# A graph layer on one core: node scores by VectorE dot products, adjacency sums issued a pair ahead, results evacuated in two halves, and the running sum of e on GpSimd

**Trace summary.** One profiled execution on the slowest core, in us unless ns is written; L12 is line 12 of the kernel. 1 busy time (PEld: TensorE's weight loads), 2 busy tenths in 40 slices (PEclk: granted clock), 3 DMA queues, 4 the chain that ended last, 5 costly groups with the idle time before them and its releaser, 6 DMA issues.

```text
span 259.3 us, 3602 instructions
## 1 busy us (share of the span) xinstructions
PE 220.1 (85%) x1248; PEld 180.1 (69%) x1248; DVE 165.4 (64%) x288; ACT 138.2 (53%) x250; POOL 50.2 (19%) x84
## 2 busy tenths in 40 slices
PE   0669797979996999999979999999799999963910
PEld 0658686767774787878767878787678788853910
DVE  0138156562777764887788777786887778625364
ACT  1164275366567539565766475755865655313230
POOL 2799950000000000111101110101010101101042
PEclk9999989997999999999999999999999999997775
DMA  5999522040314040405140504000000000001001
GB/s 151 377 369 354 187 56 106 4 162 0 96 69 162 0 162 3 162 0 185 26 160 14 170 20 174 11 20 0 1 23 21 0 23 0 20 0 40 4 20 61
DMA packets 15090, 22.13 MB, mean 85 GB/s; under 512 B 2016, under 2 KB 6752, under 8 KB 15072
## 3 DMA queue, kind: packets, MB, share of 16 engines
q1 hardware_dynamic: 13984, 21.89, 24.8%
q10 hardware_dynamic: 1088, 0.00, 0.2%
HBM read 19.80 MB, written 2.10 MB: 84 GB/s over the span
## 4 chain that ended last, share of the span: by engine, by line
PE 70%; issue 9%; ACT 8%; DVE 5%; POOL 3%; DMA 2%; SPq 0%; POOLq 0%; DVEq 0%; ACTq 0%
PE acc L296 23%; PE acc L310 18%; PE acc L316 9%; PE post_bank L335 6%; PE tp_bank L283 5%; ACT aq_t L437 3%; DMA x_sb<-in_x_dram 2%; ACT e_hi L444 2%; DVE den_parts L553 2%; PE post_bank L263 2%; ACT a_t L432 2%; POOL y L716 2%; PE post_bank L252 2%; PE post_bank L270 1%; DVE t_lo L566 1%
## 5 line engine op out<-in xcount | busy, mean ns | idle before, releaser
L530 DVE SCALAR_TENSOR_TENSOR e_t<-w_row,p_col,aq_t 128x512 f32<-128x512 f32 x64 | 49.1, 775 | 42.4 <-ACT aq_t L437 42.3
L296 PE MATMUL acc<-a_t,x_parts 128*128 128x512 f32 x256 | 71.2, 423 | 4.9 <-DVE t_lo L566 4.9
L310 PE MATMUL acc<-e_hi,x_parts 128*128 128x512 f32 x256 | 66.7, 402 | 0.0
L432 ACT ACTIVATE a_t<-tp_bank 128x512 fp32r<-128x512 bf16 x64 | 38.4, 600 | 44.6 <-PE tp_bank L283 44.6
L296 PEld LDWEIGHTS acc<-a_t,x_parts 128*128 128x128 f32 x256 | 48.6, 201 | 15.2 <-issue 3.0
L310 PEld LDWEIGHTS acc<-e_hi,x_parts 128*128 128x128 f32 x256 | 45.9, 189 | 8.5
L437 ACT ACTIVATE aq_t<-tp_bank,q_col 128x512 f32<-128x512 bf16 x64 | 44.1, 689 | 0.0
L538 DVE TENSOR_TENSOR e_lo<-e_t,e_hi 128x1024 fp32r<-128x1024 f32 x32 | 39.9, 1246 | 5.2 <-ACT e_hi L444 5.2
L716 POOL TENSOR_TENSOR y<-x_sb,mix 128x256 f32<-128x256 f32 x16 | 12.3, 766 | 133.5 <-ACT mix L471 133.5
L316 PE MATMUL acc<-e_lo,x_parts 128*128 128x512 f32 x128 | 34.2, 389 | 0.0
L444 ACT ACTIVATE e_hi<-e_t 128x1024 fp32r<-128x1024 f32 x32 | 34.1, 1065 | 0.0
(11 more groups left out here) (79 smaller groups left out, 176.5 us busy)
## 6 DMA issues: line engine op xcount, KB each, us to landing
raw<-in_adj_dram SPq DMA_DIRECT2D x16, 1024.0 KB, 5.2
x_sb<-in_x_dram SPq DMA_DIRECT2D x4, 512.0 KB, 10.7
out_dram<-y_out SPq DMA_DIRECT2D x16, 128.0 KB, 1.7
w_raw<-in_L_gnn_W_sa_dram SPq DMA_DIRECT2D x1, 256.0 KB, 3.0
early<-in_L_gnn_a_sa_dram SPq DMA_DIRECT2D x1, 256.0 KB, 4.7
w_raw<-in_L_gnn_W_gcnb_dram SPq DMA_DIRECT2D x1, 256.0 KB, 11.0
bias_bc<-in_L_gnn_b_gcnb_dram SPq DMA_DIRECT2D x1, 128.0 KB, 8.3
vecs<-in_L_gnn_Wa_dram ACTq DMA_DIRECT2D x1, 1.0 KB, 3.2
```

Source lines behind the costliest of these rows:

```text
L296: mm = nc.tensor.matmul(acc[A0 + h][:, :], x_parts[:, part, t, h * P:(h + 1) * P], a_t[:, u % A_SLOTS, :], start=(t == 0 and part == HI), ...
L310: nc.tensor.matmul(acc[E0 + h][:, :], x_parts[:, part, t, h * P:(h + 1) * P], e_hi[:, k % E_PAIRS, i, :], start=(t == 0 and part == HI), s ...
L432: nc.scalar.activation(a_t[:, u % A_SLOTS, :], adjT, ACT.Copy).then_inc(a_ready, 1)
L530: nc.vector.scalar_tensor_tensor(out=e_t[:, k % E_PAIRS, i, :], in0=w_row[:, c, :], scalar=p_col[:, u % T:u % T + 1], in1=aq_t[:, u % AQ_S ...
```

**Starting point.**

| | us |
|---|---|
| time, median of 3 runs (lowest to highest) | 262.55 (260.65 to 262.94) |
| the profiled execution: its own time | 261.21 |
| the profiled execution: its span | 259.3 |
| PE busy | 220.1 (85%) |
| VectorE (DVE) busy | 165.4 (64%) |
| ScalarE (ACT) busy | 138.2 (53%) |
| GpSimd (POOL) busy | 50.2 (19%) |
| making `e` on VectorE, 128x512, 64 times | 49.1, mean 775 ns |
| low part of `e` on VectorE, 128x1024, 32 times | 39.9, mean 1246 ns |
| running sum of `e` on VectorE, 128x1024, 28 times | 34.4 (29.3 + 5.1), mean 1219 and 1268 ns |
| the four dot products of 128x256 that VectorE has already | 1.5, mean 422 ns |
| transposes of `x` and score matmuls on PE | 14.6 (5.5 + 9.1) |

**Task.**

```python
h       = x @ W_sa
s_left  = h @ a_sa[0, :256];  s_right = h @ a_sa[0, 256:]
scores  = s_left[:, None] + s_right[None, :]
e       = where(adj != 0, exp(-leaky_relu(scores, 0.01)), 0)
x_a     = (e / (e.sum(1) + 1e-5)) @ h
x_b     = adj @ (x @ W_gcnb) + b_gcnb
attn_a  = sigmoid(concat(adj @ x, x) @ Wa.T + ba)      # attn_b likewise with Wb, bb
out     = layernorm(x + sigmoid(attn_a * x_a + attn_b * x_b))
```

**Change tried.**

- Scores: the vectors `W_sa @ a` are spread over all partitions by four transposes, and VectorE takes the dot product of each `x` block with them (32 dot products of 128x256), straight into columns. The gates' own share of `x` is 32 more dot products on VectorE, next to the block that needs them. The transposes of `x`, their copies on ScalarE and the score matmuls are gone.
- Order on TensorE: a pair's transposes share one PSUM bank, and go two pairs ahead; the adjacency products go one pair ahead of the `e` products. Sixteen transposes without use stand at the very start.
- A chunk's sums are evacuated in two halves, the adjacency banks one pair before the `e` banks, also at the end of the kernel, where the first half now stands ahead of the statistics of the last two blocks of the chunk before.
- The projections of a chunk's four blocks stand behind pairs 1, 2, 4 and 5 of the next chunk, not 1, 3, 5 and 7.
- The running sum of `e` runs on GpSimd. VectorE may write a slot of `e_t` again only when GpSimd has added it. GpSimd adds before it serves a block's residual in the same pair.
- The high part of the first four `x` blocks is made on ScalarE, and the row `a_sa` is loaded from ScalarE's queue.

The core of the diff:

```diff
...
 ROWS = 512
 RAW_SLOTS = 5
-LOOK = 4
-A_SLOTS = 8
+AHEAD = 2
+WARM_UP = 16
+A_SLOTS = 6
...
+        PROJECT_AT = (1, 2, 4, 5)
 
         def blocks_at(k):
 
             c, at = k // CPAIRS - 1, k % CPAIRS
-            return (c, at // 2) if 0 <= c < LAST and at % 2 == 1 else None
+            return (c, PROJECT_AT.index(at)) if 0 <= c < LAST and at in PROJECT_AT else None
...
+            def spread_vecs():
+                pe.wait_ge(vecs_ready, 2 * KH)
+                for side in range(2):
+                    for k in range(KH):
+                        mm = nc.tensor.transpose(post_bank[0][:, side * d + k * P:side * d + (k + 1) * P],
+                                                 vecs[:, k, side:side + 1].to_broadcast([P, P]), ident_f[:, :])
+                mm.then_inc(v_rows_in_psum, 1)
+
...
+            for _ in range(WARM_UP):
+                nc.tensor.transpose(post_bank[1][:, 0:P], ident_f[:, :], ident_f[:, :])
+            spread_vecs()
+            transpose_adj(0)
+            transpose_adj(1)
+            sum_adj_pair(0)
+            spread_s_left(0)
+            for k in range(PAIRS):
+                if k + AHEAD < PAIRS:
+                    transpose_adj(k + AHEAD)
+                if k + 1 < PAIRS:
+                    sum_adj_pair(k + 1)
                 sum_e(k)
...
+            act.wait_ge(x_loaded[0], 16)
+            nc.scalar.activation(x_parts[:, HI, 0:GROUP, :].rearrange("p t d -> p (t d)"),
+                                 x_sb[:, 0:GROUP, :].rearrange("p t d -> p (t d)"), ACT.Copy).then_inc(x_hi_ready, GROUP)
+            for k in range(PAIRS):
+                copy_adj(k)
+                if k in (0, 2, 4, 6):
...
+                scale_adj(k)
+                if k == 0:
...
+                if k >= CPAIRS and k % CPAIRS == 0:
+                    high_sums(k // CPAIRS - 1, A0)
+                if k:
                     high_e(k - 1)
-                if k in (1, 2, 4):
-                    copy_xT((0, 1, 2, 0, 3)[k])
-                c = (k - AHEAD + 1) // CPAIRS - 1
-                if (k - AHEAD + 1) % CPAIRS == 0 and 0 <= c < LAST:
-                    high_sums(c)
-            high_sums(LAST)
+                if k >= CPAIRS and k % CPAIRS == 1:
+                    high_sums(k // CPAIRS - 1, E0)
...
+            squash(LAST * BLOCKS - 2)
+            high_sums(LAST, A0)
+            squash(LAST * BLOCKS - 1)
+            high_sums(LAST, E0)
...
+            def dots(side, g):
+                if side == 0 and g == 0:
+                    dve.wait_ge(v_rows_in_psum, 1)
+                dve.wait_ge(x_loaded[g], 16)
+                for t in range(g * GROUP, (g + 1) * GROUP):
+                    if t >= GROUP:
+                        dve.wait_ge(dots_ready[side], t - GROUP + 1)
+                    nc.vector.tensor_tensor_reduce(out=products[:, t % GROUP, :], in0=x_sb[:, t, :],
+                                                   in1=post_bank[0][:, side * d:(side + 1) * d], scale=1.0,
+                                                   scalar=0.0, op0=ALU.mult, op1=ALU.add,
+                                                   accum_out=s_col[:, side, t:t + 1]).then_inc(dots_ready[side], 1)
...
+                    dve.wait_ge(den_added, pair_added(k - E_PAIRS))
...
+            def gate_dots(q):
+                if q == 0:
+                    dve.wait_ge(gate_rows_loaded, 16 * 2)
+                if q >= 2:
+                    dve.wait_ge(z_ready, q - 1)
+                for col in range(2):
+                    if q:
+                        dve.wait_ge(gate_dots_ready, 2 * (q - 1) + col + 1)
+                    nc.vector.tensor_tensor_reduce(out=gate_products[:, col, :], in0=x_sb[:, q, :],
+                                                   in1=gate_rows[:, col, :], scale=1.0, scalar=0.0, op0=ALU.mult,
+                                                   op1=ALU.add, accum_out=gate_x[:, q % 2, col:col + 1]
+                                                   ).then_inc(gate_dots_ready, 1)
+
...
+            dots(0, 0)
+            dots(1, 0)
+            for k in range(PAIRS):
+                edge_weights(2 * k)
+                edge_weights(2 * k + 1)
+                if k in (0, 2, 4):
+                    dots(1, k // 2 + 1)
+                if k in (1, 3, 5):
+                    dots(0, k // 2 + 1)
+                if k >= CPAIRS and k % CPAIRS == 0:
+                    low_sums(k // CPAIRS - 1, A0)
+                if k:
                     low_e(k - 1)
-                if k < PAIRS:
-                    add_to_den(k)
-                    if k % CPAIRS == CPAIRS - 1:
-                        join_den(k // CPAIRS)
-                c = (k - AHEAD + 1) // CPAIRS - 1
-                if (k - AHEAD + 1) % CPAIRS == 0 and 0 <= c < LAST:
-                    low_sums(c)
-                at = blocks_at(k - AHEAD) if k >= AHEAD else None
+                if k >= CPAIRS and k % CPAIRS == 1:
+                    low_sums(k // CPAIRS - 1, E0)
+                at = blocks_at(k - AHEAD - 2)
+                if at is not None:
+                    statistics(at[0] * BLOCKS + at[1])
+                    normalise(at[0] * BLOCKS + at[1])
+                at = blocks_at(k - AHEAD)
                 if at is not None:
                     if at[1] == 0:
                         over_den(at[0])
+                    gate_dots(at[0] * BLOCKS + at[1])
                     gate_sums(*at)
-                at = blocks_at(k - AHEAD - 1) if k >= AHEAD + 1 else None
+                at = blocks_at(k - AHEAD - 1)
                 if at is not None:
                     mix_block(*at)
-                at = blocks_at(k - AHEAD - 2) if k >= AHEAD + 2 else None
-                if at is not None:
-                    statistics(at[0] * BLOCKS + at[1])
-                    normalise(at[0] * BLOCKS + at[1])
-            low_sums(LAST)
+            mix_block(LAST - 1, BLOCKS - 1)
+            low_e(PAIRS - 1)
+            low_sums(LAST, A0)
+            for q in (LAST * BLOCKS - 2, LAST * BLOCKS - 1):
+                statistics(q)
+                normalise(q)
+            gate_dots(LAST * BLOCKS)
+            gate_dots(LAST * BLOCKS + 1)
+            low_sums(LAST, E0)
...
-                    nc.gpsimd.tensor_copy(x_parts[:, HI, t, :], x_sb[:, t, :]).then_inc(x_hi_ready, 1)
+                if g:
+                    pool.wait_ge(x_loaded[g], 16)
+                    for t in range(g * GROUP, (g + 1) * GROUP):
+                        nc.gpsimd.tensor_copy(x_parts[:, HI, t, :], x_sb[:, t, :]).then_inc(x_hi_ready, 1)
...
+            def residual(q):
...
+            for k in range(PAIRS):
+                add_to_den(k)
+                if k % CPAIRS == CPAIRS - 1:
+                    join_den(k // CPAIRS)
+                at = blocks_at(k - AHEAD - 2)
+                if at is not None:
+                    residual(at[0] * BLOCKS + at[1])
+            for q in range(LAST * BLOCKS - 2, T):
+                residual(q)
...
```

More of the change, by code:

```diff
@@ L83, in build @@
         w_parts = sb("w_parts", [P, 2, 2, KH, GC], F32R)
[L84 to L88, removed]
+        vecs = sb("vecs", [P, KH, 2], F32)
+        a_bc = early[:, 0:2 * d]
+        products = early[:, 2 * d:6 * d].rearrange("p (i d) -> p i d", d=d)
+        gate_rows = sb("gate_rows", [P, 2, d], F32)
+        gate_products = sb("gate_products", [P, 2, d], F32)
+        gate_x = sb("gate_x", [P, 2, 2], F32)
+        s_col = sb("s_col", [P, 2, T], F32)
+        s_clip = sb("s_clip", [P, 2, T], F32)
         p_col = sb("p_col", [P, T], F32)
@@ L134, in build @@
         vecs_ready = sem("vecs_ready")
+        v_rows_in_psum = sem("v_rows_in_psum")
         x_hi_ready = sem("x_hi_ready")
         x_lo_ready = sem("x_lo_ready")
[L137 to L140, removed]
+        dots_ready = [sem("left_dots_ready"), sem("right_dots_ready")]
+        clip_ready = [sem("left_clip_ready"), sem("right_clip_ready")]
+        gate_rows_loaded = sem("gate_rows_loaded")
+        gate_dots_ready = sem("gate_dots_ready")
         exps_ready = sem("exps_ready")
+        u_col_ready = sem("u_col_ready")
         u_ready = sem("u_ready")
@@ L198, in build, with pair_added, adj_t @@
         DEN_AT = 300
+        def pair_added(k):
+            return k // CPAIRS * (CPAIRS - 1) + max(k % CPAIRS, 1)
+        def adj_t(u):
+            return tp_bank[u // 2 % 2][:, :].bitcast(BF16)[:, u % 2 * ROWS:(u % 2 + 1) * ROWS]
         block = ctx.enter_context(nc.Block())
@@ L217, in _ @@
             sp.dma_start(w_raw[:, TO_G, :, 0:d], w_gcnb.rearrange("(k p) n -> p k n", p=P)).then_inc(w_gcnb_loaded, 16)
+            for col, row in ((0, wa), (1, wb)):
+                sp.dma_start(w_raw[:, TO_G, :, d + col:d + col + 1], row[0:1, 0:d].rearrange("a (k p) -> p k a", p=P),
+                             allow_slow_non_contiguous=True).then_inc(gate_w_loaded, 16)
+                sp.dma_start(gate_rows[:, col, :], row[0, d:2 * d].partition_broadcast(P)).then_inc(gate_rows_loaded, 16)
```

(165 more changed lines are left out.)

50 lines of the change are left out of this document (14 added, 36 removed).

**Forecast.** The prediction took TensorE to set the pace in the middle, with gains at the two ends: 262.6 - 16 (start) - 5 (end) + 6 (middle) = about 247 us, range 237 to 261; faster 0.84, within 1% 0.07, slower 0.09.

**After the run.** Run time went up by 12.4%.

The changed kernel takes 294.44 us (median of 4 runs, 292.67 to 294.84), the kernel before 261.60 us beside it: a ratio of 1.124, 95% interval 1.116 to 1.133. It is slower by 32.8 us. The profiled execution took 294.50 us, its span is 292.7.

A forecast was written before the change was run, and what follows sets the result against it.

The forecast's parts named there:

- its work there does not change, so I look for the gain at the two ends: Middle of the kernel: TensorE sets the pace at 50.2 us a chunk, its work unchanged, so gains come at start and end.
- The middle by VectorE's throughput, 6 us: Middle: VectorE loses 34.4 us of adds, gets about 27 of dot products, may need 52 a chunk; 2 lost in each of three.
- Contention between GpSimd and VectorE: Middle: both slow each other when streaming; making e takes 1.09 us against mean 0.775, GpSimd's four adds 4.58 instead of 2.78.
- The other side: Middle: shared slowing and residuals' wait make VectorE the limit at 60 us a chunk, costing 30, about 271 us; slower 0.09.
- The start, 16 us: First chunk: round trips go, GpSimd's setup (about 36 us) then holds it; second chunk begins at about 68 instead of 83.69.
- The end, 5 us: Kernel end: TensorE waits 6.4 us for the first evacuated sums; evacuating the adjacency half first saves an estimated 5 us.
- The three terms of the forecast: Whole kernel: start gains about 16 us, end gains 5, middle loses 6.

**Why the prediction was wrong.**

The forecast was 247 us (237 to 261) and faster; it is 294.44 us, slower by 12.4%.

**The main cause.** VectorE's mix of a block, which reads the result of the block's second projection out of PSUM, stands too late in VectorE's program order. The next block's second projection writes the same single PSUM bank, so TensorE waits for the mix: 27.6 us in six waits of up to 5.7 us, two in each of three chunks, where a block stands behind the pair right after another's. With nothing changed but the mix put ahead of the low part, the statistics and the gate dot products, these waits fell to 0.8 us and the kernel took 263.18 us instead of 294.44. With the blocks spread to pairs 1, 3, 5 and 6 instead, they fell to 10.0 us and the kernel took 284.33 us. The second cause is the running sum on GpSimd: put back on VectorE alone, 269.2 us. With the mix ahead and the sum back on VectorE the kernel took 245.41 us, 15.4 less than the kernel before, so the other parts of the change, taken together and with the mix ahead, are a gain; none of them was run alone.

**The step that failed: "its work there does not change, so I look for the gain at the two ends".** The forecast took TensorE's pace in the middle, 50.2 us a chunk, as given. TensorE's sums and projections there indeed did not change, but what it waits for did. The blocks were moved from every second pair to pairs that are partly adjacent, and the prediction never asked which buffer that makes TensorE wait for. The second and third chunks take 68 us each instead of 50.2. The middle, from the second chunk's first adjacency product to the last `e` product, lost 51.8 us of span. Its windows in the kernel before, in the change as made, and in the change with the mix ahead and the sum back on VectorE (from and to, length, busy time and instructions of TensorE, its weight loads, VectorE, ScalarE and GpSimd, then granted clock, DMA share, GB/s):

```profile
83.69:229.80 146.11, 143.42 (x821) 116.08 (x822) 109.72 (x186) 87.69 (x151) 14.12 (x21) 1.00 0.16 53
...
74.79:272.70 197.91, 160.14 (x850) 130.97 (x851) 141.52 (x228) 93.89 (x166) 84.69 (x48) 0.91 0.13 45
...
66.60:218.70 152.10, 147.80 (x850) 122.15 (x851) 129.04 (x247) 93.10 (x166) 16.17 (x21) 1.00 0.17 58
```

TensorE stood idle there for 37.8 us instead of 2.7. Of it, 27.6 are waits on mix and 5.4 waits on the gates (ScalarE's reading of the first projection). It was busy for 160.1 us, where the third kernel needs 147.8 for the same 850 instructions: 12.3 us more of slower matmuls, such as those at half rate behind a wait, and the mean granted clock is 0.91 instead of 1.00. These three make 45.3 us; the middle of the third kernel is itself 6.0 us longer than before, and 0.5 of the 51.8 is left over.

**The middle by VectorE's throughput, 6 us.** The forecast asked how much work VectorE has in a chunk (52 us), and lost 2 us for each. But VectorE was busy for 141.5 of the 197.9 us of the middle, about 47 a chunk and less than the 52 that were forecast, so the middle's length is not a matter of throughput. In one wait of TensorE for a mix, 5.67 us long, VectorE was busy by the records nearly all the time, but with work that stood ahead of the mix in its order, and about 3.0 us of that were added beside GpSimd (a low part of 3.17 us instead of 1.25, a dot product of 1.48 instead of 0.42).

**Contention between GpSimd and VectorE.** The direction was right, the victim was not. The forecast took it from the making of `e` (1.09 us beside GpSimd) and spread it thinly. That mean rose only from 775 to 882 ns. The low part rose from 1246 to 2243 ns, since it often comes up just when `e` is made and GpSimd's add of it begins (in one case both began within 0.04 us, and the low part took 3.43 us). With the sum put back on VectorE it was 1235 ns. The trade moved nothing off VectorE: VectorE's busy time is 203.1 us with the sum on GpSimd and 193.5 with the sum put back.

**The other side, named but misread.** 271 us was held possible, by shared slowing and the wait for the residual, at 60 us a chunk. The residual was not it: in the change as made VectorE's statistics wait for it 4.5 us in all. The shared slowing was part of it: with the sum back on VectorE alone the kernel took 25.2 us less. But 20.4 us of waits on mix stayed even then, and the place of the mix is not in that alternative.

**The start, 16 us.** The reasoning was right (GpSimd's setup holds the first chunk, and VectorE waits 9.3 us for the first add at its fourth pair), the size was not. The setup ended at 38.06 us instead of 36, the first add at 40.43 instead of 39, and the second chunk began at 74.8 us instead of 68: 8.9 us gained. Rows of the change as made:

```profile
38.06 2.37 POOL L730 TENSOR_TENSOR den_parts<-e_t 128x1024 f32<-128x1024 f32 x1
...
40.55 3.56 DVE L532 SCALAR_TENSOR_TENSOR e_t<-w_row,p_col,aq_t 128x512 f32<-128x512 f32 x2 [9.32 <-POOL den_parts L730]
...
46.48 1.21 DVE L540 TENSOR_TENSOR e_lo<-e_t,e_hi 128x1024 fp32r<-128x1024 f32 x1
...
47.75 2.07 PE L319 MATMUL acc<-e_lo,x_parts 128*128 128x512 f32 x4 [8.45 <-DVE e_lo L540]
```

The forecast let the pairs go on from the end of that add. But TensorE stood for the low part of the pair before, which VectorE reached only behind two makings of `e`, four dot products and a clip: TensorE went on at 47.75 us, 7.3 behind the add. The 27.0 us from there to the second chunk are near what was forecast, five pairs of 5.5. With the sum back on VectorE alone the second chunk began at 66.7.

**The end, 5 us.** It was 9.5: from the last product to the end of the span 20.0 us instead of 29.5. With the mix ahead it was 23.4 us, 6.1 gained, near the forecast. Why the end is shorter with the late mix stays open.

The three terms of the forecast come out at 16.6 us in span for the kernel with the mix ahead and the sum on VectorE (17.1 at the start, 5.5 at the end, 6.0 lost in the middle), near the 15 that were forecast for the change. That is no proof of the forecast's reasons: it priced the start with GpSimd in it, and the loss in the middle by contention, which are not in that kernel.

What is open: with the mix ahead, the sum on GpSimd still costs 17.8 us (263.18 against 245.41; in span 20.4: 8.4 at the start, 12.6 in the middle, 0.6 gained behind). How much of the middle's part is the low part held up (1.90 us in the mean against 1.22) and how much the residual behind the add (14.5 us of VectorE's waiting) was not tried.

**What to carry to other kernels.**

When blocks of work are moved closer together, list for each the buffer that it writes and who must have read it, and count how many places that reader stands behind in its own engine's order; the same work can then cost a wait a block (here 27.6 us in six waits), and slower matmuls behind it (12.3 us more in the middle). Put what releases the critical engine (a mix of 0.48 us) ahead of longer work that it does not stand for yet (a low part of up to 3.4 us): TensorE's waits on the low part did not grow by it (13.4 us before the reorder, 13.5 after). A sum of 34.4 us moved from VectorE to GpSimd did not come off VectorE here, because VectorE's low part then waited for GpSimd's adds (31.9 us more in all); look at what VectorE does in the very moment that GpSimd starts.

**What the runs showed of the hardware.**

In these rows VectorE and GpSimd do not share: one waits for the whole instruction of the other. They are of the timeline of the change as made, VectorE and GpSimd, first with GpSimd ahead, then with VectorE ahead (in brackets the idle time before an instruction, and what ended it).

```profile
114.76 3.43 DVE L540 TENSOR_TENSOR e_lo<-e_t,e_hi 128x1024 fp32r<-128x1024 f32 x1
...
114.72 2.39 POOL L730 TENSOR_TENSOR den_parts<-den_parts,e_t 128x1024 f32<-128x1024 f32 x1 [2.44 <-DVE e_t L532]
...
84.34 1.21 DVE L540 TENSOR_TENSOR e_lo<-e_t,e_hi 128x1024 fp32r<-128x1024 f32 x1
...
84.50 3.30 POOL L730 TENSOR_TENSOR den_parts<-den_parts,e_t 128x1024 f32<-128x1024 f32 x1 [3.68 <-DVE e_t L532]
```

With the add first, the add takes its usual 2.39 us and ends at 117.11, and the low part ends 1.08 us later, about its own length. With the low part first, it takes its usual 1.21 us and ends at 85.55, and the add takes 0.9 us more and ends 2.25 us behind it. The Trainium skill, page "SBUF — State Buffer", section "Who interferes with whom", says that a VectorE instruction with two SBUF inputs contends with a GpSimd instruction that reads SBUF, and that the order of issue decides who waits; these rows agree.

A small instruction with one input in SBUF was held up as well, and one with its second input in PSUM was not. The same kernel's timeline, first chunk.

```profile
49.62 0.41 DVE L515 CUSTOM_DVE_ANT_0 early<-x_sb,post_bank 128x256 f32<-128x256 f32 x1
...
50.42 1.08 DVE L521 TENSOR_SCALAR s_clip<-s_col 128x4 f32<-128x4 f32 x1
...
49.10 2.37 POOL L730 TENSOR_TENSOR den_parts<-den_parts,e_t 128x1024 f32<-128x1024 f32 x1 [2.56 <-DVE e_t L532]
```

A clip of 128x4 (its shortest run in this kernel is 0.24 us) took 1.08 us and ended at 51.50, with the add's end at 51.47. The dot product, with one input in SBUF and one in PSUM, ran at its usual 0.41 us in the middle of the add. A gate dot product with both inputs in SBUF took 1.48 us beside GpSimd's join of 2.12 us, and 0.42 without GpSimd.
